# A routed mixture of experts on eight cores: the top six taken on unnormalised exponentials, the factor applied later, and the shared expert's products re-placed

### What does this kernel compute?

```python
T, E, F, K, R, TOPK = tokens, 64, 8, 8, 8, 6
scores = softmax(x @ gate_weight.T)                      # T x 64
topk_w, topk_idx = top_k(scores, 6)
w_dense = zeros((T, E)).at[arange(T)[:, None], topk_idx].add(topk_w)
flat = w_dense[:, inv_mapping]                           # T x 8 x 8
scalar = flat.sum(-1)                                    # one share for each expert
soft = softmax(where(flat == 0, -1e9, flat), axis=-1)    # over the 8 of an expert
# each expert: xe = x + soft @ muW.T, then gate, up and down, with low-rank parts weighted by soft
y = einsum('fth,tf->th', outs, scalar)
shared = silu(x @ sh_gate_W.T) * (x @ sh_up_W.T) @ sh_down_W.T
out = layernorm(x + y + shared)
```

### Which lines change?

- The exponentials go straight to the tile `soft1` that the maximum reads, without being divided by their sum. The sum (`mass1`) and its reciprocal (`part1`) are made after the kept values.
- The second exponential gets `part1` as its scale, one value for each token, so it is two instructions, one for each tile. The shares are multiplied by `part1` once they are summed.
- The masked exponentials stand in rows of nine, the ninth a constant of 1e-30; the sum runs over all nine, and the clamp of the sum at 0.5 goes.
- On TensorE five of the shared expert's blocks stand ahead of the kept values' turn instead of eight; the others are spread over the following steps, and the `keep_busy` passes there go. On ScalarE the three silus are taken apart: one before each of the two stack parts, and the third after them.

```diff
--- before.py
+++ after.py
@@ -184,7 +184,9 @@
         top8, kept, keptT = sb("top8", TILES * 8), sb("kept", TILES * E), sb("keptT", TOK, E)
         e2, part2 = sb("e2", TILES * FK), sb("part2", TILES * F)
         at = TILES * FK
-        e2_kept, mass2 = bank[3][:, at:2 * at], bank[3][:, 2 * at:2 * at + TILES * F]
+        guarded = bank[3][:, at:at + TILES * F * (F + 1)].rearrange("p (n k) -> p n k", k=F + 1)
+        e2_kept, at = guarded[:, :, 0:F], at + TILES * F * (F + 1)
+        mass2 = bank[3][:, at:at + TILES * F]
         shares, softT = sb("shares", TILES * F), sb("softT", TOK, FK)
 
 
@@ -824,14 +826,14 @@
                                    route_w[:, SD_AT + n * D:SD_AT + (n + 1) * D], start=n == 0, stop=n == SI - 1)
                 mm.then_inc(share_y, 1)
 
-            for n in range(2):
-                shared_in(n, 0)
-                shared_in(n, 1)
+            shared_in(0, 0)
+            shared_in(0, 1)
+            shared_in(1, 0, (0,))
             pe.wait_ge(kept_ready, 1)
             for t in range(TILES):
                 mm = pe.transpose(kept_bank[0:E, t * P:(t + 1) * P], kept[:, t * E:(t + 1) * E], ident[:, :])
             mm.then_inc(kept_turned, 1)
-            shared_in(2, 0, (0,))
+            shared_in(1, 0, (1,))
             pe.wait_ge(keptT_ready, 1)
             pe.wait_ge(onehot_ready, 2)
             for t in range(TILES):
@@ -839,9 +841,8 @@
                 mm = pe.matmul(flat_bank[:, t * FK:(t + 1) * FK], keptT[:, t * P:(t + 1) * P], onehot[:, :],
                                start=True, stop=True)
             mm.then_inc(flat_ready, 1)
-            shared_in(2, 0, (1,))
-            shared_in(2, 1)
-            keep_busy(kept_bank, 3)
+            shared_in(1, 1)
+            shared_in(2, 0)
             for g in range(2):
                 pe.wait_ge(soft2_ready, g + 1)
                 for t in range(TILES):
@@ -857,7 +858,7 @@
                 if f:
                     pe.wait_ge(xe_lo_ready, f)
                 else:
-                    keep_busy(shared_out_bank, 2)
+                    shared_in(2, 1, (0,))
                     pe.wait_ge(shares_ready, 1)
                 if e == 0:
                     pe.wait_ge(mu_hi_ready, g + 1)
@@ -943,6 +944,7 @@
                 mm.then_inc(down_ready, 1)
 
             expert_inputs(0)
+            shared_in(2, 1, (1,))
             shared_out(0)
             low_rank(0)
             expert_inputs(1)
@@ -1116,22 +1118,30 @@
                            ).then_inc(x2T_act, 1)
 
 
-            act.wait_ge(routed, 2)
-            act.activation(e1, e1, ACT.Exp).then_inc(exp1_ready, 1)
+            act.wait_ge(routed, 3)
+            act.activation(soft1[:, :].rearrange("p (t e) -> p t e", t=TILES)[:, :, 0:E], e1.rearrange("p (t e) -> p t e", t=TILES),
+                           ACT.Exp).then_inc(exp1_ready, 1)
             act.wait_ge(kept_turned, 1)
             act.activation(keptT[:, :], kept_bank[0:E, 0:TOK], ACT.Copy).then_inc(keptT_ready, 1)
             act.wait_ge(flat_ready, 1)
-            act.activation(e2[:, :], flat_bank[:, 0:TILES * FK], ACT.Exp).then_inc(exp2_ready, 1)
+            act.wait_ge(routed, 7)
+            for t in range(TILES):
+                of_t = slice(t * FK, (t + 1) * FK)
+                ins = act.activation(e2[:, of_t], flat_bank[:, of_t], ACT.Exp, scale=part1[:, t:t + 1])
+            ins.then_inc(exp2_ready, 1)
             def stack_part(g):
                 act.wait_ge(soft_turned, g + 1)
                 if g:
                     act.wait_ge(softT_ready, g + 1)
                 act.activation(soft_stack[g], soft_bank[g][0:SK, 0:TOK], ACT.Copy).then_inc(stack_hi, 1)
 
-            for n in range(SI):
+            def shared_gate(n):
                 act.wait_ge(up_ready, n + 1)
                 act.activation(shared_silu[n], shared_bank[n][:, 0:TOK], ACT.Silu).then_inc(ssilu_ready, 1)
+
+            shared_gate(0)
             stack_part(0)
+            shared_gate(1)
 
 
             def input_hi(f):
@@ -1169,6 +1179,7 @@
                 act.activation(inner_hi[f % 2][rows, c], src, ACT.Copy).then_inc(inner_hi_ready, 1)
 
             stack_part(1)
+            shared_gate(2)
             input_hi(0)
             low_part(0)
             for f in range(F):
@@ -1391,7 +1402,7 @@
             l3 = logit_bank[:, 0:TILES * E].rearrange("p (t e) -> p t e", t=TILES)
             e13 = e1.rearrange("p (t e) -> p t e", t=TILES)
             flat = flat_bank[:, 0:TILES * FK]
-            e2_8 = e2_kept.rearrange("p (t k) -> p t k", k=F)
+            by_expert = lambda t: t.rearrange("p (n k) -> p n k", k=F)
             rest3 = rest.rearrange("p (t e) -> p t e", t=TILES)
 
             def shared_product(n):
@@ -1399,50 +1410,49 @@
                 dve.tensor_tensor(shared_inner[n][:, 0:TOK], shared_bank[n][:, TOK:2 * TOK], shared_silu[n], ALU.mult
                                   ).then_inc(sinner_ready, 1)
 
+            dve.memset(guarded[:, :, F:F + 1], 1e-30).then_inc(routed, 1)
             dve.wait_ge(logit_ready, 1)
             dve.tensor_reduce(top1[:, :], l3, AX.X, ALU.max).then_inc(routed, 1)
-            dve.wait_ge(routed, 1)
+            dve.wait_ge(routed, 2)
             dve.tensor_tensor(e13, l3, wide(top1, TILES, E), ALU.subtract).then_inc(routed, 1)
+            dve.wait_ge(constants_ready, 5)
             dve.wait_ge(exp1_ready, 1)
-            dve.tensor_reduce(mass1[:, :], e13, AX.X, ALU.add).then_inc(routed, 1)
-            dve.wait_ge(routed, 3)
-            dve.reciprocal(part1[:, :], mass1[:, :]).then_inc(routed, 1)
-            dve.wait_ge(routed, 4)
-            dve.wait_ge(constants_ready, 5)
-            dve.tensor_tensor(s3[:, :, 0:E], e13, wide(part1, TILES, E), ALU.mult).then_inc(routed, 1)
-            dve.wait_ge(routed, 5)
-
             for t in range(TILES):
                 ins = dve.max(top8[:, t * 8:(t + 1) * 8], soft1[:, t * EX:(t + 1) * EX])
             ins.then_inc(routed, 1)
-            dve.wait_ge(routed, 6)
+            dve.wait_ge(routed, 4)
             for t in range(TILES):
                 ins = dve.match_replace(rest[:, t * EX:(t + 1) * EX], top8[:, t * 8:(t + 1) * 8],
                                         soft1[:, t * EX:(t + 1) * EX], 0.0)
             ins.then_inc(routed, 1)
-            dve.wait_ge(routed, 7)
+            dve.wait_ge(routed, 5)
             dve.tensor_tensor(kept[:, :].rearrange("p (t e) -> p t e", t=TILES), s3[:, :, 0:E], rest3[:, :, 0:E], ALU.subtract
                               ).then_inc(kept_ready, 1)
+            dve.tensor_reduce(mass1[:, :], s3[:, :, 0:E], AX.X, ALU.add).then_inc(routed, 1)
+            dve.wait_ge(routed, 6)
+            dve.reciprocal(part1[:, :], mass1[:, :]).then_inc(routed, 1)
             dve.wait_ge(exp2_ready, 1)
-            dve.scalar_tensor_tensor(e2_kept, flat, 0.0, e2[:, :], ALU.is_gt, ALU.mult).then_inc(mass2_ready, 1)
+            dve.scalar_tensor_tensor(e2_kept, by_expert(flat), 0.0, by_expert(e2[:, :]), ALU.is_gt, ALU.mult).then_inc(mass2_ready, 1)
             dve.wait_ge(mass2_ready, 1)
-            dve.tensor_reduce(mass2, e2_8, AX.X, ALU.add).then_inc(mass2_ready, 1)
+
+            dve.tensor_reduce(mass2, guarded, AX.X, ALU.add).then_inc(mass2_ready, 1)
             dve.wait_ge(mass2_ready, 2)
-
-            dve.tensor_scalar(mass2, mass2, 0.5, None, ALU.max).then_inc(mass2_ready, 1)
+            dve.reciprocal(part2[:, :], mass2).then_inc(mass2_ready, 1)
             dve.wait_ge(mass2_ready, 3)
-            dve.reciprocal(part2[:, :], mass2).then_inc(mass2_ready, 1)
-            dve.wait_ge(mass2_ready, 4)
             for g in range(2):
                 for t in range(TILES):
                     at, n = (g * TILES + t) * SK, t * F + g * HALF_E
-                    of_expert = lambda x: x.rearrange("p (o f k) -> p o f k", o=1, f=HALF_E).to_broadcast([P, 3, HALF_E, F])
+                    of_expert = lambda x: x.rearrange("p (o f) k -> p o f k", o=1).to_broadcast([P, 3, HALF_E, F])
                     ins = dve.tensor_tensor(soft3[:, at:at + SK].rearrange("p (c f k) -> p c f k", c=3, f=HALF_E),
-                                            of_expert(e2_kept[:, n * F:(n + HALF_E) * F]),
+                                            of_expert(e2_kept[:, n:n + HALF_E]),
                                             part2[:, n:n + HALF_E].rearrange("p (o f k) -> p o f k", o=1, k=1)
                                             .to_broadcast([P, 3, HALF_E, F]), ALU.mult)
                 ins.then_inc(soft2_ready, 1)
-            dve.tensor_reduce(shares[:, :], flat.rearrange("p (t k) -> p t k", k=F), AX.X, ALU.add).then_inc(shares_ready, 1)
+            dve.tensor_reduce(shares[:, :], flat.rearrange("p (t k) -> p t k", k=F), AX.X, ALU.add).then_inc(mass2_ready, 1)
+            dve.wait_ge(mass2_ready, 4)
+            dve.wait_ge(routed, 7)
```

(2 more changed lines are left out.)

### What does the profiler show before the change?

How to read it: one execution, slowest core, us unless ns; L and a number is a source line. 1 busy time by engine, 2 the same in 40 slices (tenths; PEclk the granted TensorE clock), 3 DMA queues, 4 the chain that set the end, 5 groups by cost and what they waited for, 6 DMA issues and landing times.

```text
span 179.4 us, 3446 instructions; the slowest of 8 cores (176.7 to 179.4 us)
## 1 busy us (share of the span) xinstructions
PE 167.1 (93%) x1220; PEld 149.3 (83%) x1220; DVE 122.0 (68%) x281; ACT 103.1 (57%) x278; POOL 92.9 (52%) x85
## 2 busy tenths in 40 slices
PE   7999999999689999999989989989899999999980
PEld 7988898999687777898965777869799999999960
DVE  0168666364589987933335655766799999999674
ACT  4066757599656965344326261624977857856341
POOL 0071005095297648700005999995689889881000
PEclk9999999999999999999999999999999999999996
DMA  5899999999982000291599998014813980000001
GB/s 132 237 237 135 269 187 344 323 295 335 334 295 88 0 0 0 62 391 40 155 158 323 296 336 292 8 53 96 265 44 90 266 355 9 0 4 2 4 0 60
DMA packets 9442, 29.25 MB, mean 163 GB/s; under 512 B 2128, under 2 KB 4176, under 8 KB 7888
## 3 DMA queue, kind: packets, MB, share of 16 engines
q1 hardware_dynamic: 9424, 29.03, 54.5%
HBM read 28.69 MB, written 0.33 MB: 162 GB/s over the span
## 4 chain that ended last, share of the span: by engine, by line
PE 53%; DVE 20%; DMA 13%; ACT 7%; issue 4%; POOL 1%; ACTq 0%; DVEq 0%
DMA Wo<-in_Wo 13%; PE bank L514 7%; PE bank L643 6%; PE bank L516 6%; PE bank L515 6%; PE bank L532 4%; PE bank L624 4%; PE bank L552 4%; PE bank L814 3%; DVE x L1522 3%; ACT inner_hi L1169 3%; DVE yT_r L1469 2%; DVE w_lo L1508 2%; DVE bank L1465 2%; PE bank L578 2%
## 5 line engine op out<-in xcount | busy, mean ns | idle before, releaser
L514 PE MATMUL bank<-yT_r,w_hi 128*128 128x256 f32 x64 | 18.6, 291 | 0.0
L515 PE MATMUL bank<-yT_r,w_hi 128*128 128x256 f32 x64 | 18.1, 283 | 0.0
L516 PE MATMUL bank<-yT_r,w_lo 128*128 128x256 f32 x64 | 18.1, 282 | 0.0
L441 POOL TENSOR_TENSOR x_lo<-x_all,x_hi 128x512 fp32r<-128x512 f32 x8 | 11.2, 1404 | 12.7 <-ACT x_hi L974 12.7
L507 POOL TENSOR_TENSOR w_lo<-qp,w_hi 128x512 fp32r<-128x512 f32 (+1 forms) x12 | 14.2, 1202 | 5.7 <-ACT w_hi L1157 5.7
L578 PE MATMUL bank<-xT,qp 128*128 128x128 f32 x128 | 15.7, 276 | 0.0
L578 PEld LDWEIGHTS bank<-xT,qp 128*128 128x128 f32 x128 | 15.0, 192 | 0.3 <-issue 0.2
L456 POOL TENSOR_TENSOR probs<-probs,share 128x512 f32<-128x512 f32 x8 | 8.3, 1041 | 12.9 <-DVE share L1266 12.9
L1246 DVE SCALAR_TENSOR_TENSOR QT_lo<-bank,bq,QT_hi 128x256 fp32r<-128x256 f32 x16 | 7.0, 479 | 9.3 <-ACT QT_hi L989 9.3
L514 PEld LDWEIGHTS bank<-yT_r,w_hi 128*128 128x128 f32 x64 | 12.2, 190 | 1.0 <-issue 1.0
L488 POOL TENSOR_TENSOR xT<-xT,Wq 128x384 f32<-128x384 f32 x2 | 2.0, 1015 | 20.8 <-DMA Wq<-in_expert_scale 20.8
(11 more groups left out here) (249 smaller groups left out, 587.3 us busy)
## 6 DMA issues: line engine op xcount, KB each, us to landing
qp<-in_expert_w SPq DMA_DIRECT2D x4, 1024.0 KB, 11.7
Wq<-in_expert_scale SPq DMA_DIRECT2D x8, 320.0 KB, 10.5
Wq<-in_Wq SPq DMA_DIRECT2D x8, 256.0 KB, 6.2
xT<-in_xT SPq DMA_DIRECT2D x4, 512.0 KB, 14.2
x_all<-in_x SPq DMA_DIRECT2D x4, 512.0 KB, 14.9
Wo<-in_Wo SPq DMA_DIRECT2D x1, 2048.0 KB, 23.1
ctxT<-in_ctxT SPq DMA_DIRECT2D x1, 2048.0 KB, 26.7
ctx_all<-in_ctx SPq DMA_DIRECT2D x1, 2048.0 KB, 8.9
```

Of the source, the lines that this page charges most:

```text
L441: pool.tensor_tensor(x_lo[:, c], x_all[:, c], x_hi[:, c], ALU.subtract).then_inc(x_lo_ready, 1)
L514: pe.matmul(out, w_parts[0], x_parts[0], start=start, stop=False)
L515: pe.matmul(out, w_parts[0], x_parts[1], start=False, stop=False)
L516: return pe.matmul(out, w_parts[1], x_parts[0], start=False, stop=stop)
```

### How long did it take before?

| | |
|---|---|
| time, three runs | 183.77, 183.12, 180.61 us; median 183.12 |
| profiled execution: its own time | 181.21 us |
| its span | 179.4 us on the slowest core (176.7 to 179.4 on the eight) |
| TensorE busy | 167.1 us, 93% |
| VectorE busy | 122.0 us, 68% |
| ScalarE busy | 103.1 us, 57% |
| GpSimd busy | 92.9 us, 52% |
| chain that ended last | TensorE 53%, VectorE 20%, DMA 13%, ScalarE 7% of the span |
| 107.9 to 112.0 us | TensorE 4.10 of 4.10 us busy, VectorE 2.48, ScalarE 0.60 |
| 112.0 to 116.0 us | TensorE 3.97 of 4.00 us busy, VectorE 2.53, ScalarE 2.92 |
| 131.0 to 165.0 us | TensorE 34.00 of 34.00 us busy, VectorE 32.42, ScalarE 24.19 |

### What did the forecast say?

The prediction took one chain across the engines, from the router's logits to the first expert, to bound the kernel. A start near 182.3 us less a net 1.25 us gave 181.1 us, range 179.0 to 182.9.

### Did it help?

The edit cost 1.2% of the run time.

The changed kernel is slower. Over 22 executions each its median is 183.06 us against 180.86 us for the kernel before; the ratio is 1.0118 with a 95% interval of 1.0093 to 1.0142. The profiled execution took 182.17 us.

A forecast was written before the change was run, and what follows sets the result against it.

The forecast's parts named there:

- Normalising leaves the chain, 0.85 us: First softmax, ahead of the maximum: sum, reciprocal and multiply leave, 0.85 us; kept values complete at about 110.1 instead of 110.95.
- The turn of the kept values moves up by 1.25 us: On TensorE: with five blocks ahead instead of eight, free by about 110.0 instead of 111.41, the turn moves up some 1.25 us.
- The second exponential costs half of its 0.28 us more: Second exponential, on the chain: becomes two instructions, by estimate half of its 0.28 us more.
- One more small multiply, about 0.2 us like the dropped clamp, in a gap where VectorE idled 0.21 us: Shares, on VectorE: one more small multiply, about 0.2 us like the clamp, where VectorE idled 0.21 us.
- The spreading transfer moves with the chain and does not hold the gain back: Transfer spreading the turned softmax, which ended a 1.36 us wait at 120.91: starts about 1.25 us earlier too.
- The net gain of 1.25 us reaches the end whole: First turned softmax copy begins near 114.15 instead of 115.43, about 1.25 us earlier; the shift reaches the kernel's end almost whole.
- The way to the other side: the third silu and the gaps of the dropped fillers cost 2 us: ScalarE's third silu, ahead of the first expert's input, and dropped filler passes' gaps: if costing 2 us, kernel ends near 183.
- The starting point of 182.3 us: Time of the kernel before: middle, near 182.3 us, of three times from 180.61 to 183.77 and the profiled execution at 181.21.

### Why was the prediction wrong?

A gain of 1.25 us was forecast; the kernel took 2.20 us more, 183.06 instead of 180.86 us. The main cause: the new multiply of the shares by the late factor has both operands in SBUF, the memory that a core's engines work from, and where GpSimd was in its 4.51 us subtract of the second expert's weights at that moment, VectorE's instruction lasted until the subtract ended: 1.61 to 2.36 us instead of 0.17 us on four of eight cores, on each of them to 0.03 or 0.04 us behind the subtract's end. It stands on the chain of work that ended last, ahead of the first copy of the turned softmax. With nothing but one of its operands moved to PSUM, where TensorE's products land, the changed kernel's ratio to the kernel before went from 1.0118 (0.0025 either way) to 0.9955 (0.9921 to 0.9989), from 183.06 to 180.05 us. And one such instruction, put alone into the kernel before, made it slower (1.0055, 1.0013 to 1.0098). An undisturbed core, below, is one on which the multiply did not wait for the subtract.

Point by point:

- *Normalising leaves the chain, 0.85 us.* Right, a little over-sized. From the start of the first routing reduce to the end of the kept values it was 3.01 us before and 2.25 us after on an undisturbed core: 0.76 us.
- *The turn of the kept values moves up by 1.25 us.* Right in kind, over-sized. TensorE is no longer in the way: it begins the turn 2.30 us after the reduce, 0.05 us behind the kept values. But the forecast counted from the end of the passes ahead of the turn, 111.41 us; the trace of the kernel before has the turn itself begin at 111.25 us, 3.31 us after the reduce, so it moved up by 1.01 us.

```profile
111.25 0.38 PE L832 MATMUL bank<-ident,kept 128*64 128x128 f32 x2
```

- *The second exponential costs half of its 0.28 us more.* Under-sized: the two instructions took 0.52 us, 0.24 more.
- *One more small multiply, about 0.2 us like the dropped clamp, in a gap where VectorE idled 0.21 us.* This is the step that failed. Its price was taken from the clamp, which read one operand, in PSUM; most instructions of the chain had one in PSUM. The multiply has both in SBUF. The size was right where GpSimd was not in the way (0.17 us) and wrong by up to 2.19 us where it was. What GpSimd did in that stretch was never put beside it, though the trace of the kernel before had the same subtract running from 112.07 to 116.59 us on its slowest core:

```profile
112.07 4.52 POOL L500 TENSOR_TENSOR w_lo<-x_all,w_hi 128x2048 fp32r<-128x2048 f32 x1
```

That trace also held a sign of the price. Another VectorE instruction with both operands in SBUF, which makes the low part of the second group of experts, took 0.41 us on cores 1, 2, 4 and 6, but 1.22 us on core 3, where GpSimd was scaling weights at that moment. The two lines, from the timelines of VectorE and of GpSimd on core 3:

```profile
117.58 1.22 DVE L1455 TENSOR_TENSOR PT_lo<-softT,PT_lo 32x256 fp32r<-32x256 f32 x1
```

```profile
117.52 1.01 POOL L488 TENSOR_TENSOR qp<-qp,Wq 128x384 f32<-128x384 f32 x1
```

The Trainium skill, on its page "SBUF — State Buffer", states in the section "Who interferes with whom" that a VectorE instruction with two SBUF inputs contends with a GpSimd instruction that reads SBUF, and in the section "SBUF: two separate sides" that whichever of the two starts first has the shared pair of ports for its whole length. The trace agrees: on the slowest core the multiply ended at 114.69 us and the subtract at 114.66 us.

- *The spreading transfer moves with the chain and does not hold the gain back.* On an undisturbed core this held: the first low-rank product came 12.26 us after the reduce instead of 12.97 us, still released by that transfer. On the slowest core it came 15.22 us after it, released by TensorE.
- *The net gain of 1.25 us reaches the end whole.* Over-sized, where nothing is in the way: the first copy of the turned softmax came 6.55 us after the reduce on an undisturbed core instead of 7.49 us, 0.94 us sooner. That did reach the end whole: 71.25 to 71.72 us from reduce to end before, 70.42 to 70.74 us with the operand in PSUM, whose time was 0.45% (0.8 us) below the kernel before.
- *The way to the other side: the third silu and the gaps of the dropped fillers cost 2 us.* Nearly the right time, 183 us, by coincidence: it put 0.75 us on a start that was 1.4 us too high, where the kernel lost 2.20 us. No such cost shows: with both in the kernel and only the operand moved, no core lost. But the gap that the multiply opened brought a lower clock. TensorE idled 2.50 us on the slowest core and was then granted half its clock until about 122 us. The old filler passes would not have closed such a gap: with them in place and the one added instruction, TensorE still idled up to 1.61 us, and on one core the clock fell. Core by core, the excess over the undisturbed 70.44 us was 1.51, 2.06, 2.91 and 4.01 us, of which the multiply's own excess over 0.17 us is 1.44, 1.62, 1.90 and 2.19 us; what remains, 0.07, 0.44, 1.01 and 1.82 us, falls on the cores with the lower clock. Filler passes in that gap, with the multiply as long as ever, brought the ratio from 1.0118 to 1.0023.
- *The starting point of 182.3 us.* The kernel before had a median of 180.86 us over 22 executions, so the middle of four times lay 1.4 us too high. Without the failed step the same reasoning would have forecast about 179.6 us from the true median; the kernel with the operand in PSUM measured 180.05 us.

The time of a kernel on eight cores is that of its worst core. Which cores meet the subtract depends on when GpSimd starts it (106.28 us on the earliest core, 110.15 us on the latest), and that on when the first expert's scale factors land: on every core the subtract starts 16.2 us behind GpSimd's first scaling, which ends a wait of 17.8 to 20.9 us for that transfer. The mean core lost little: from reduce to end the eight cores' mean is 71.75 us, against 71.49 us before. The slowest lost 2.7 us, 74.45 against 71.72.

### What carries over to other kernels?

Before an instruction is put on VectorE's chain, count its SBUF operands and look at what GpSimd is in the middle of then, on every core; with one operand in PSUM the same instruction did not wait here. If the operand can't be moved, shorter GpSimd instructions bound the wait: four of 1.27 us instead of one of 4.51 us took the ratio from 1.0118 to 0.9967. And weigh filler passes against the longest gap on any core, not the usual one: ten filler products in the new gap kept the clock up on the cores that waited, and cost the undisturbed ones about 1.2 us.

### What did the runs show of the hardware?

- Such a wait of VectorE for GpSimd stands in the profile as busy time of the waiting instruction (2.36 us for 16 values per partition), with no idle time in front and no releaser. Its end, at the end of a GpSimd instruction, gives it away. It was not only the long subtract: in the changed kernel with filler passes in the gap, core 3's multiply ran from 112.30 to 113.58 us, while GpSimd's next, small subtract ran from 112.29 to 113.55 us. A cast, with one operand, did it too: on core 0 of the changed kernel the multiply took 0.26 us and ended at 112.76 us, the cast at 112.72 us.
- TensorE's clock fell to 1.2 GHz after idle times of 2.50, 2.20 and 1.92 us, and stayed at 2.4 GHz after 1.75 us on another core of the same execution. In the kernel before with the one added instruction, its old filler passes still in place, it fell on a core that had idled 1.58 us (0.50 from 119 to 121 us) and stayed up on one with 1.61 us. So the length of one gap alone does not decide it; what does was not settled here.
